# Expert biases added by VectorE through a register, token weights applied by ScalarE beside the dense experts, eight output buffers

## The diff under test

The products with the one-hot row go, and so do the VectorE steps that made the row. VectorE adds the bias while it moves a block's output out of PSUM: all eight bias rows are copied to every partition by one transfer, and a register, loaded with the block's expert, picks the row. The weight is no longer applied to a block's output. It stays in `tok_w`, and ScalarE multiplies the results that were read back by it, in the dense steps, into two buffers from which VectorE adds. `grouped_x` loses a column. The output buffers go from ten to eight, and the pieces are spread to the last dense step.

```diff
-    NXG, NYG, NROUTE, NGOT = 4, 10, 14, 5
-    TAB, TAB_ALL = 21, 24
-
-
-    xs = nc.dram_tensor("grouped_x", [NROWS, D + 2], F32, kind="Internal").ap()
+    NXG, NYG, NROUTE, NGOT = 4, 8, 14, 5
+    TAB, TAB_ALL = 18, 21
...
+        b2_rows = pt_sb[:, 1, :, :].rearrange("p a n -> p (a n)")[:, 0:NE * D]
...
-              + [v_sb[:, t, SEQ:2 * SEQ] for t in range(NT)] + [pt_sb[:, 1, r, SEQ:2 * SEQ] for r in range(2)])
+              + [v_sb[:, t, SEQ:2 * SEQ] for t in range(NT)])
+        weighed = [done_pt[:, i * 4 * D:(i + 1) * 4 * D] for i in range(2)]
...
-        PIECES_AT = {6: 1, 7: 1, 8: 2, 9: 1, 10: 1, 11: 1, 12: 2, 13: 2, 14: 1}
+        PIECES_AT = {6: 1, 7: 1, 8: 2, 9: 1, 10: 1, 11: 1, 12: 2, 13: 1, 14: 1, 15: 1}
...
+            sp.wait_ge(z_ready, NPAIR * NB)
+            sp.dma_start(b2_rows, b2.rearrange("e d -> (e d)").unsqueeze(0).broadcast_to([P, NE * D])).then_inc(d_bias, 16)
...
-                need(sp, got_used, r - NGOT + 1)
+                need(sp, got_added, 2 * (r - NGOT + 1))
...
+            def weigh(r, half):
+                act.wait_ge(d_got[r % NGOT], 16 * (r // NGOT + 1))
+                piece = PIECES.index((r, half))
+                need(act, got_added, piece - 1)
+                both = got[r % NGOT].rearrange("p (k t d) -> p k t d", k=2, t=NT)
+                to = weighed[piece % 2].rearrange("p (k t d) -> p k t d", k=2, t=2)
+                for t in (2 * half, 2 * half + 1):
+                    last = act.activation(to[:, :, t % 2, :], both[:, :, t, :], ACT.Copy, scale=tok_w[:, r, t:t + 1])
+                last.then_inc(got_weighed, 1)
+
+            pieces = iter(PIECES)
...
+                    for piece in itertools.islice(pieces, PIECES_AT.get(n, 0)):
+                        weigh(*piece)
...
-                    link(dve.tensor_scalar(hot[:, 0:1], channel, float(NE), None, ALU.subtract))
-                    link(dve.tensor_scalar(past[:, :, 0], owner, channel, None, ALU.is_equal))
-                    link(dve.scalar_tensor_tensor(block_hot, owner, hot[:, 0:1], past[:, :, 0], ALU.is_equal, ALU.add))
...
             def block_output(j):
                 dve.wait_ge(yg_down, j + 1)
                 need(dve, d_yg[j % NYG], 32 * (j // NYG))
-                dve.wait_ge(d_xg[j % NXG], 32 * (j // NXG + 1))
-                weights = route[:, j % NROUTE, :, 0:1].bitcast(F32)
+                bias = b2_rows[:, bass.ds(experts[j] * D, D)].unsqueeze(1).broadcast_to([P, 2, D])
                 dve.tensor_tensor(yg[j % NYG].rearrange("p (s d) -> p s d", s=2),
-                                  yg_bank[j % 2][:, :].rearrange("p (s d) -> p s d", s=2),
-                                  weights.broadcast_to([P, 2, D]), ALU.mult).then_inc(yg_ready, 1)
+                                  yg_bank[j % 2][:, :].rearrange("p (s d) -> p s d", s=2), bias, ALU.add)\
+                   .then_inc(yg_ready, 1)
+
+            experts = []
+
+            def block_expert(j):
+                experts.append(dve.value_load(tab_exp[0:1, j:j + 1], min_val=0, max_val=NE - 1))
             last_pair = NPAIR * NB - 1
             z_part(last_pair - 1)
...
             xg_copy(1)
             z_part(last_pair)
             hidden_lo(0)
+            block_expert(0)
+            dve.wait_ge(d_bias, 16)
             for j in range(NBLK):
+                if j + 1 < NBLK:
+                    block_expert(j + 1)
...
             def combine(r, half):
-                dve.wait_ge(d_got[r % NGOT], 16 * (r // NGOT + 1))
-                first, second = (got[r % NGOT][:, (k * NT + 2 * half) * D:(k * NT + 2 * half + 2) * D] for k in range(2))
+                piece = PIECES.index((r, half))
+                dve.wait_ge(got_weighed, piece + 1)
+                first, second = (weighed[piece % 2][:, k * 2 * D:(k + 1) * 2 * D] for k in range(2))
                 tokens = x_tiles(r, 2 * half, 2)
                 dve.tensor_tensor(tokens, tokens, first, ALU.add).then_inc(got_sum, 1)
-                dve.wait_ge(got_sum, PIECES.index((r, half)) + 1)
-                last = dve.tensor_tensor(tokens, tokens, second, ALU.add)
-                if half == 1:
-                    last.then_inc(got_used, 1)
+                dve.wait_ge(got_sum, piece + 1)
+                dve.tensor_tensor(tokens, tokens, second, ALU.add).then_inc(got_added, 1)
...
-                    pe.matmul(y, block_hot[:, j:j + 1].broadcast_to([P, P]), b2s[0], start=True, stop=False)
                     parts = [hg_parts[j % 2][r][:, s * P:(s + 1) * P] for r in range(2)]
                     for i, r in ((0, 0), (0, 1), (1, 0)):
-                        last = pe.matmul(y, parts[i], w2_both[:, r, bass.ds(expert * D, D)], start=False, stop=(i == 1))
+                        last = pe.matmul(y, parts[i], w2_both[:, r, bass.ds(expert * D, D)],
+                                         start=(i == 0 and r == 0), stop=(i == 1))
```

More of the change, by code:

```diff
@@ L120, in build_layer @@
     NROWS = NE * REGION + SPARE_ROWS
-    NXG, NYG, NROUTE, NGOT = 4, 10, 14, 5
-    TAB, TAB_ALL = 21, 24
-    xs = nc.dram_tensor("grouped_x", [NROWS, D + 2], F32, kind="Internal").ap()
+    NXG, NYG, NROUTE, NGOT = 4, 8, 14, 5
+    TAB, TAB_ALL = 18, 21
+    xs = nc.dram_tensor("grouped_x", [NROWS, D + 1], F32, kind="Internal").ap()
     ys = nc.dram_tensor("token_y", [2 * NS * SEQ + (2 * NE - 1) * GB, D], F32, kind="Internal").ap()
@@ L144, in build_layer @@
         xnT = sb("xnT", [P, 2, 2, NC, SEQ], F32R)
-        xn = sb("xn", [P, NT, D + 2])
+        xn = sb("xn", [P, NT, D + 1])
         k_dup = sb("k_dup", [P, 2, 2, 2, SEQ], F32R)
@@ L165, in build_layer @@
         b1_sb = sb("b1_sb", [P, weight_slot(NE - 1) + 1])
-        route = sb("route", [P, NROUTE, 2, 2], U32)
+        route = sb("route", [P, NROUTE, 2], U32)
         gate_raw = sb("gate_raw", [P, NC, NE])
@@ L181, in build_layer @@
         sel_pad = sb("sel_pad", [P, NT, 32])
-        tok_w = sb("tok_w", [P, ND, NT])
+        tok_w = sb("tok_w", [P, NB, NT])
         counts = sb("counts", [P, 33])
@@ L207, in build_layer @@
         b2s = [w_part(0, 0)[:, r * D:(r + 1) * D] for r in range(2)]
+        b2_rows = pt_sb[:, 1, :, :].rearrange("p a n -> p (a n)")[:, 0:NE * D]
         selT = [w_part(0, 0)[:, 2 * D + r * SEQ:2 * D + (r + 1) * SEQ] for r in range(2)]
-        block_hot = earlier[:, 0:NBLK]
-        free_route = route[:, :, :, :].rearrange("p j s c -> p (j s c)")[:, 0:2 * (NE - 1)].bitcast(F32)
+        free_route = route[:, :, :].rearrange("p j s -> p (j s)")[:, 0:2 * (NE - 1)].bitcast(F32)
         pad_route = gate_raw[:, :, :].rearrange("p c e -> p (c e)")
@@ L298, in build_layer @@
         d_pad = sem("d_pad")
+        d_bias = sem("d_bias")
         gates_hi, gates_lo, pick_ready = sem("gates_hi"), sem("gates_lo"), sem("pick_ready")
@@ L310, in build_layer @@
         d_got = [sem(f"d_got{i}") for i in range(NGOT)]
-        got_sum, got_used = sem("got_sum"), sem("got_used")
+        got_weighed, got_sum, got_added = sem("got_weighed"), sem("got_sum"), sem("got_added")
         up_ready, h_ready = sem("up_ready"), sem("h_ready")
@@ L323, in build_layer @@
         PIECES = [(r, half) for r in range(NS) for half in range(2)]
-        PIECES_AT = {6: 1, 7: 1, 8: 2, 9: 1, 10: 1, 11: 1, 12: 2, 13: 2, 14: 1}
+        PIECES_AT = {6: 1, 7: 1, 8: 2, 9: 1, 10: 1, 11: 1, 12: 2, 13: 1, 14: 1, 15: 1}
         FIRST_RESULT_AT = {10: (0, 1), 11: (2, 3)}
-        TABLES_IN = {6: (0, 1), 7: (2,), 8: (3, 4), 9: (5,), 10: (6, 7)}
+        TABLES_IN = {6: (0, 1), 7: (2,), 8: (3, 4), 9: (5,), 10: (6,)}
         W1_HI_IN, W2_HI_IN = {10: 0, 11: 1}, {13: 0, 14: 1}
@@ L391, in load_tokens @@
                              x[b].rearrange("(t p) d -> p t d", p=P)).then_inc(d_x, 16)
-            zeros = mask[:, 0:D + 1]
+            zeros = mask[:, 0:D]
             def no_expert(i):
@@ L399, in no_expert @@
                 sp.wait_ge(const_set, 9)
-                sp.dma_start(xs[at:at + GB, 0:D + 1].rearrange("(s p) d -> p s d", p=P),
-                             zeros.unsqueeze(1).broadcast_to([P, 2, D + 1])).then_inc(d_pad, 16)
-                sp.dma_start(xs[at:at + GB, D + 1:D + 2].rearrange("(s p) d -> p s d", p=P),
+                sp.dma_start(xs[at:at + GB, 0:D].rearrange("(s p) d -> p s d", p=P),
+                             zeros.unsqueeze(1).broadcast_to([P, 2, D])).then_inc(d_pad, 16)
+                sp.dma_start(xs[at:at + GB, D:D + 1].rearrange("(s p) d -> p s d", p=P),
                              free_route[:, 2 * i:2 * i + 2].unsqueeze(2), allow_slow_non_contiguous=True).then_inc(d_pad, 16)
@@ L410, in pad @@
                     end = sp.value_load(tab_end[0:1, e:e + 1], min_val=e * REGION, max_val=e * REGION + NS * SEQ)
-                    sp.dma_start(xs[bass.ds(end, GB), 0:D + 1].rearrange("(s p) d -> p s d", p=P),
-                                 zeros.unsqueeze(1).broadcast_to([P, 2, D + 1])).then_inc(d_pad, 16)
-                    sp.dma_start(xs[bass.ds(end, GB), D + 1:D + 2].rearrange("(s p) d -> p s d", p=P),
```

(27 more changed lines are left out.)

## The computation

```python
x = x + attention(layernorm(x))          # x: 8 x 512 x 256, 16 heads of 64, causal
xt = layernorm(x)                        # as rows of 256
gates = softmax(xt @ gate_w)             # 8 experts
topk_g, topk_i = top_k(gates, 2)
tok_w = topk_g.sum(-1)
sel = one_hot_any(topk_i)
h = gelu(einsum('nd,edh->enh', xt, w1) + b1[:, None, :])
y = einsum('enh,ehd->end', h, w2) + b2[:, None, :]
x = x + einsum('end,ne,n->nd', y, sel, tok_w)
```

## Baseline

| what | value |
| --- | --- |
| time, median of 3 runs | 1037.55 us (1037.4 to 1038.22) |
| profiled execution | 1038.74 us, span 1037.0 us |
| granted TensorE clock | 0.998 of full |
| busy over the span: PE, DVE, ACT, POOL | 97%, 68%, 75%, 41% |
| the part after 885 us: ACT L865 Gelu and L869 copy of 128x512 | 690 and 632 ns each |
| DVE L1239, L1243, L1251, one of each per block | 683, 429 and 684 ns |
| DVE L1316, one per dense step | 691 ns |
| last DVE additions of a result (L1295) | end near 1030.4 us |

### One profiled run, no edit

The page is one execution under the profiler, slowest core; times in us unless marked ns, Lnnn a source line. Parts: engine busy times, 40 slices in busy tenths (PEclk is TensorE's granted clock), DMA queues, the critical chain, the costliest instruction groups (busy, mean ns, idle before and its releaser), DMA issues.

```text
span 1037.0 us, 19720 instructions
## 1 busy us (share of the span) xinstructions
PE 1010.4 (97%) x6348; PEld 802.0 (77%) x6348; DVE 702.2 (68%) x2201; ACT 776.1 (75%) x1991; POOL 425.3 (41%) x700
## 2 busy tenths in 40 slices
PE   7899999999999999999999999999999999999998
PEld 4678777777778777778787777778687877699887
DVE  6765656766677667667676766676766678477657
ACT  5887878777787778787868777777878787756553
POOL 3333333323642355234533363336333545557730
PEclk9999999999999999999999999999999999999999
DMA  6233222211221121111211121111111433568556
GB/s 234 51 82 82 72 63 61 62 42 42 63 51 32 42 72 52 41 42 42 62 41 42 41 83 42 41 40 59 47 42 41 118 88 86 132 164 211 158 225 231
DMA packets 58677, 83.55 MB, mean 81 GB/s; under 512 B 19152, under 2 KB 45328, under 8 KB 57808
## 3 DMA queue, kind: packets, MB, share of 16 engines
q1 hardware_dynamic: 53296, 67.82, 24.9%
q0 software_dynamic: 5280, 14.47, 3.9%
HBM read 26.06 MB, written 22.62 MB: 47 GB/s over the span
## 4 chain that ended last, share of the span: by engine, by line
PE 83%; DVE 7%; ACT 5%; issue 1%; DMA 1%; POOL 1%; SPq 0%; DVEq 0%; ACTq 0%
PE aux_bank L1338 16%; PE kq_bank L1338 16%; PE sc_bank L1391 13%; PE z_bank L1423 12%; PE pt_bank L1405 11%; DVE s_sb L959 2%; PE pt_bank L1551 2%; ACT pt_sb L707 2%; ACT s_sb L695 2%; PE sc_bank L1624 2%; PE kq_bank L1538 1%; PE sc_bank L1538 1%; PE sc_bank L1529 1%; DVE q_stk L948 1%; PE aux_bank L1434 1%
## 5 line engine op out<-in xcount | busy, mean ns | idle before, releaser
L555 POOL TENSOR_SCALAR s_sb<-s_sb,row_inv 128x512 f32<-128x512 f32 x504 | 261.7, 537 | 488.2 <-DVE row_inv L968 486.7
L695 ACT ACTIVATE s_sb<-s_sb,neg_max 128x512 f32<-128x512 f32 (+3 forms) x512 | 282.1, 554 | 12.2 <-DVE neg_max L959 6.3
L959 DVE CUSTOM_DVE_ANT_0 s_sb<-sc_bank,mask 128x512 f32<-128x512 f32 (+3 forms) x512 | 220.2, 486 | 78.3 <-PE sc_bank L1391 77.7
L707 ACT ACTIVATE pt_sb<-pt_bank 128x512 f32<-128x512 f32 (+1 forms) x384 | 198.7, 518 | 50.3 <-PE pt_bank L1405 48.7
L1338 PE MATMUL kq_bank<-xnT,w_split 128*128 128x512 f32 x756 | 204.1, 405 | 2.3 <-DVE k_dup L938 0.9
L1405 PE MATMUL pt_bank<-ident,s_sb 128*128 128x128 f32 x1280 | 187.8, 277 | 13.8 <-ACT pt_sb L707 10.9
L1391 PEld LDWEIGHTS sc_bank<-k_dup,q_stk 128*128 128x128 f32 x1024 | 171.8, 189 | 24.0 <-issue 1.2
L1391 PE MATMUL sc_bank<-k_dup,q_stk 128*128 128x512 f32 (+3 forms) x1024 | 177.9, 316 | 0.4 <-DMA k_dup<-k_dup 0.3
L1338 PEld LDWEIGHTS kq_bank<-xnT,w_split 128*128 128x128 f32 x756 | 133.0, 188 | 50.2 <-issue 12.2
L1423 PE MATMUL z_bank<-pt_sb,v_sb 128*64 128x512 f32 (+3 forms) x1024 | 166.5, 446 | 0.6 <-ACT pt_sb L707 0.6
L1405 PEld LDWEIGHTS pt_bank<-ident,s_sb 128*128 128x128 f32 x1280 | 139.4, 140 | 34.5 <-issue 23.2
(11 more groups left out here) (214 smaller groups left out, 1072.9 us busy)
## 6 DMA issues: line engine op xcount, KB each, us to landing
k_dup<-k_dup SPq DMA_DIRECT2D x128, 256.0 KB
xnT<-grouped_x SPq DMA_DIRECT2D x31, 256.0 KB
x_sb<-x SPq DMA_DIRECT2D x8, 512.0 KB, 5.0
grouped_x<-mask SPq DMA_DIRECT2D x15, 257.0 KB, 3.5
y<-x_sb SPq DMA_DIRECT2D x7, 512.0 KB, 3.4
v_sb<-token_y SPq DMA_DIRECT2D x3, 1024.0 KB, 6.9
v_sb<-w SPq DMA_DIRECT2D x8, 256.0 KB, 3.7
w_split<-token_y SPq DMA_DIRECT2D x2, 1024.0 KB, 11.8
```

The source lines that it names most:

```text
L555: last = pool.tensor_scalar(s, s, row_inv[:, head % 2, t:t + 1], 1.0, ALU.mult, ALU.mult)
L695: act.activation(s, s, ACT.Exp, bias=neg_max[:, head % 2, t:t + 1], scale=-1.0, accum_out=row_sum[:, head % 2, t:t + 1]).then_inc(exp_done, 1)
L707: act.activation(pt_sb[:, pair % 2, head % 2, at:at + width], pt_bank[n % 2][:, 0:width], ACT.Copy)\
L959: dve.tensor_tensor_reduce(out=s_sb[:, head % 2, S_AT[t]:S_AT[t] + n], in0=sc_bank[unit][:, at:at + n], in1=mask[:, SEQ - n:SEQ], scale=-S ...
```

## Timing with the edit

About level: a run takes 0.27% more time than it did.

The changed kernel takes 1041.53 us (median of 7 runs, 1040.75 to 1042.33) against 1038.03 us of the kernel before beside it: ratio 1.0027, 95% interval 1.0017 to 1.0037. It is slower by some 0.3%. The profiled execution took 1041.57 us, with a span of 1039.8 us where before had 1037.0.

The account below looks back on a forecast made before the run. The prediction took TensorE to bound the loop over the 31 blocks. It summed 5 - 2 - 0.9 to about 2 to 3 us of gain and forecast 1034.4 us, 8 times in 10 between 1030.8 and 1038.3.

Parts of the forecast that it names:

- 5 us won less 2 and 0.9: Whole kernel: gain in the blocks, less ScalarE's wait coming back, less the last weighing at the end; about 2 to 3 us.
- The price of the load: Block loop: VectorE's register read per block costs about 0.2 us of issue, as on ScalarE.
- TensorE's saving: Loop over 31 blocks, TensorE the bound: removing 62 one-hot products of 0.115 us saves 7.1 us at most.
- the 5 us: Blocks: 5 of the 7.1 us counted, given VectorE's register reads and early routing work; dense experts start near 978 us.
- GpSimd's lateness: Scatters, some 2.5 us a block against TensorE's 2.26: the last stays where it was, read-back reads start near 999 us.
- The wait for the read-back: Dense experts: ScalarE waits in order from near 998 us for data at about 1003; about 2 us comes back.
- The weighings fit beside the experts: Dense experts: twelve weighings, two passes of about 0.63 us each, fit beside 1.32 us of work per 3.05 us expert.
- The end: Last expert: the last weighing falls ahead of its result, about 0.9 us later at the end.
- The other side that was named: Eight output buffers hold VectorE and TensorE, weighings wait in several experts: gain lost, 1040.5 us; slower given 0.12.

## Review

### Why the prediction was wrong

The forecast was 1034.4 us, faster, in a range up to 1038.3 (its own sum, 5 us won less 2 and 0.9, is 2.1 us, so the figure leaned to the fast side); it came to 1041.53 us, slower. The main cause is the register load that the change puts on VectorE, at the place where it stands. With the load taken out (every block adding one fixed bias row) the kernel took 1038.0 us; with the load added to the kernel before and nothing else, that one rose from 1038.4 to 1041.7 us; and with the load moved one instruction on, behind VectorE's copy of transposed tokens, the changed kernel took 1038.9 us beside 1038.8 us of the kernel before. The load is worth 3 us or so of time in each of the three.

- **The price of the load was the step that failed.** The prediction took 0.2 us of issue per load from ScalarE's register-addressed copies and, of the 7.1 us that the products with the one-hot row take, counted 5 us of gain in the blocks. On VectorE a load that stands behind a routing step leaves the engine empty for 0.73 us: the step's result is waited for first, then the load's three pieces run (0.30, 0.18 and 0.02 us), and only then the next copy is issued. Blocks 1 to 9, in which VectorE had little to spare, went from 21.45 to 24.74 us, and the last block output came 1.39 us later instead of 5 us earlier. The figure from ScalarE was that of a load which mostly ran under other work: there the same three pieces last 0.28, 0.15 and 0.02 us (medians), more than the 0.2 us of idle time that showed.
- **Why the place decides.** In this kernel VectorE's own queue waits after each routing step until that step has finished, and it doesn't wait after a block's output. Behind the routing step that ends at 919.27 us the load begins at 919.30, and the next copy at 920.00. A little later, with no routing step ahead, a load stands between a block output (937.12 us, for 0.68 us) and the next copy: its pieces run from 936.7 to 937.6 us, while VectorE computes, and the copy starts at 937.73. The Trainium skill, Perfetto Trace Analysis, section Sequencer Loop, says that a sequencer pushes engine instructions into a queue, in which they wait for semaphores, and starts control instructions itself. The trace agrees. The blocks show the same: blocks 2 to 5 of the changed kernel, each behind a routing step that is waited for, last 0.65 to 0.76 us longer than before; blocks 6 and 7, behind statistics that VectorE doesn't wait for, take 2.37 and 2.18 us against 2.38 and 2.36.
- **TensorE's saving was real, but not everywhere, and the 5 us were near by luck.** An undisturbed block fell from 2.26 to 2.01 us. With the load out, the last block output came 4.96 us before the old kernel's (978.45 us against 983.41). But the 5 us forecast already allowed for the load, and 0.90 of the 4.96 us had come by block 0's output, so 4.06 were won after it. None came from blocks 1 to 9: without the load they took 21.60 us against 21.45. The prediction had TensorE as the bound of all 31 blocks; in these VectorE has little room either. In the kernel before it was busy for 20.97 of 23.20 us (after the stretch and its length come the busy times of TensorE's matmuls, its weight loads and VectorE):

```profile
911.80:935.00 23.20, 23.20 (x163) 21.57 (x162) 20.97 (x51) 13.70 (x33) 15.06 (x17) 1.00 0.70 177
```

- **GpSimd's lateness was right, its consequence too small.** The scatters do hold the read-back, but they were taken to end where they did. Fed late in the early blocks, the last one started 2.5 us later (998.80 us against 996.28), so even the data came later. With the load out it started at 995.18 us, only 1.1 us earlier than before, so near where the prediction left it.
- **The wait for the read-back was right.** ScalarE did wait in order for the first data: 1.90 us in the changed kernel, which TensorE's lead hid, and 4.63 us with the load out, behind which TensorE stood idle for 1.11 us.
- **"The weighings fit beside the experts" failed where it would have mattered.** They do fit while the blocks end late: without them the changed kernel took the same 1041.5 us. But with the load out, 12 weighings and nine pairs of Gelu and copy run back to back for 26 us behind the wait. Nine experts at TensorE's 3.04 us are 27.4 us, so an estimate from these figures leaves ScalarE 1.4 us to make up a wait of 4.63. There the kernel is only as fast as before (1038.0 us), and leaving the weighing out as well brings 1035.7 us. So the forecast gain of 2 to 3 us was not to be had even with a free load: of the 4.06 us won in the blocks, 2.39 go between the last block output and the last result, and 0.7 behind it.
- **The end.** A loss of about 0.9 us from the last piece ahead of the last result was counted; the trace has 0.75 us up to that result and 0.65 us behind it. The second part was not counted: in every kernel traced with the pieces spread to the last expert 3.3 to 3.4 us pass between the last addition and the end of the span, in the two with the old spread 2.6. That the store of the last piece holds up the last result's store would explain it, but is not shown.
- **The other side that was named** gave 1040.5 us for eight buffers that hold VectorE and TensorE, and for weighings that wait. The size was near, the cause was not: with ten buffers the changed kernel took 1041.3 us.

The later blocks win back less than TensorE's saving (1.65 us of 4.8). With the load out they took 45.1 us against 49.3 before, so they won 4.2 us: the load holds most of that too. How it does so there is not taken apart; in the old kernel the same load cost the later blocks nothing (49.35 us against 49.33).

### What to carry to other kernels

Price a register load by what stands ahead of it in its own engine's order: here it hid behind work that the engine had only been handed and stood in the open behind a step that the engine waited to see finished, and on an engine with a dozen short chained steps that decided the change. Before moving work from the engine that sets the pace, count the spare time of the receiving engine in each stretch, not over the stage. And when an early stage is shortened, look for the engine whose last product the end still waits for: here it is GpSimd's scatters, and the weighings, put behind their data on an engine that runs in order, turned into a queue up to the end.

### What the runs showed of the hardware

A register load on VectorE is three pieces of its queue, with medians of 0.31, 0.18 and 0.02 us and gaps between them, 0.73 us from the routing step's end to the next copy. The Trainium skill, DMA: Bandwidth & Descriptors, section Latency and other measured facts, gives a floor of about 600 ns for a `tensor_load`. The load proper is shorter here, 0.31 us, and the whole gap longer. What was not expected is that the same 31 loads cost about 3 us of kernel time in one place and nothing measurable one instruction later.
